# Probabilities and unpacking in three VectorE steps each, a new order of VectorE's work, and the down tiles' low part taken from PSUM by VectorE

**Profiler page.** The page is one execution under the profiler, slowest core; times in us unless marked ns, Lnnn a source line. Parts: engine busy times, 40 slices in busy tenths (PEclk is TensorE's granted clock), DMA queues, the critical chain, the costliest instruction groups (busy, mean ns, idle before and its releaser), DMA issues.

```text
span 342.4 us, 4391 instructions
## 1 busy us (share of the span) xinstructions
PE 321.8 (94%) x1508; PEld 259.4 (76%) x1508; DVE 227.5 (66%) x500; ACT 156.8 (46%) x290; POOL 132.8 (39%) x127
## 2 busy tenths in 40 slices
PE   6968977999959999999999999999999999999994
PEld 5738865687847888788778887788788888888883
DVE  4795889887975565776866657758755555455553
ACT  2243752666544646454344453453444354444441
POOL 6145547375745433332233333332233333333331
PEclk9996999899989999999999999999999999999999
DMA  8930140000000000000000000000000000000002
GB/s 196 286 103 0 56 158 3 0 1 3 0 0 0 2 0 2 0 2 2 0 0 33 0 31 0 2 1 0 3 0 31 33 0 0 3 0 0 33 0 92
DMA packets 10838, 9.20 MB, mean 27 GB/s; under 512 B 3328, under 2 KB 8768, under 8 KB 10816
## 3 DMA queue, kind: packets, MB, share of 16 engines
q1 hardware_dynamic: 8144, 8.33, 8.1%
q10 hardware_dynamic: 2576, 0.59, 0.8%
q0 software_dynamic: 96, 0.01, 0.0%
HBM read 6.82 MB, written 2.10 MB: 26 GB/s over the span
## 4 chain that ended last, share of the span: by engine, by line
PE 78%; DVE 14%; ACT 3%; issue 2%; POOL 1%; POOLq 0%; DVEq 0%
PE ring_ps L1074 47%; PE acc_ps L1108 22%; DVE act L801 2%; PE att_ps L986 2%; ACT act L553 1%; DVE act L807 1%; PE ring_ps L1066 1%; PE att_ps L1030 1%; DVE second L703 1%; PE ring_ps L931 1%; DVE act L795 1%; PE att_ps L1125 1%; DVE nibbles L775 1%; DVE first L706 1%; PE att_ps L976 1%
## 5 line engine op out<-in xcount | busy, mean ns | idle before, releaser
L411 POOL TENSOR_TENSOR act_lo<-act,act_hi 128x512 fp32r<-128x512 f32 x64 | 82.8, 1294 | 181.4 <-ACT act_hi L560 181.4
L1074 PE MATMUL ring_ps<-xt_hi,w_hi 128*128 128x512 f32 (+1 forms) x262 | 106.2, 405 | 4.0 <-DVE act L801 3.0
L1074 PE MATMUL ring_ps<-xt_lo,w_hi 128*128 128x512 f32 (+1 forms) x262 | 102.8, 392 | 0.0
L1074 PE MATMUL ring_ps<-xt_hi,w_lo 128*128 128x512 f32 (+1 forms) x262 | 102.4, 391 | 0.0
L549 ACT ACTIVATE act<-ring_ps 128x512 f32<-128x512 f32 x64 | 38.3, 599 | 110.0 <-PE ring_ps L1074 109.2
L801 DVE SCALAR_TENSOR_TENSOR act<-act,ring_ps 128x512 f32<-128x512 f32 x64 | 44.0, 688 | 47.2 <-ACT act L553 47.0
L795 DVE SCALAR_TENSOR_TENSOR act<-act,ring_ps 128x512 f32<-128x512 f32 x64 | 43.9, 686 | 40.0 <-ACT act L549 39.7
L1074 PEld LDWEIGHTS ring_ps<-xt_hi,w_hi 128*128 128x128 f32 x262 | 50.4, 193 | 15.6 <-issue 2.8
L1074 PEld LDWEIGHTS ring_ps<-xt_lo,w_hi 128*128 128x128 f32 x262 | 50.5, 193 | 10.3
L1074 PEld LDWEIGHTS ring_ps<-xt_hi,w_lo 128*128 128x128 f32 x262 | 50.6, 193 | 8.8
L553 ACT ACTIVATE act<-act 128x512 f32<-128x512 f32 x64 | 40.2, 631 | 31.5 <-DVE act L795 30.9
(11 more groups left out here) (107 smaller groups left out, 277.5 us busy)
## 6 DMA issues: line engine op xcount, KB each, us to landing
out_dram<-x_sb SPq DMA_DIRECT2D x8, 256.0 KB, 2.0
x_sb<-in_x_dram SPq DMA_DIRECT2D x1, 1024.0 KB, 7.5
packed<-L_ffn_gate_W_packed_dram SPq DMA_DIRECT2D x3, 256.0 KB, 2.8
packed<-n_L_ffn_up_W_packed_dram SPq DMA_DIRECT2D x3, 256.0 KB, 3.2
packed<-L_ffn_down_W_packed_dram SPq DMA_DIRECT2D x6, 128.0 KB, 3.8
ctx_sb<-in_ctx_dram SPq DMA_DIRECT2D x2, 384.0 KB, 7.2
x_sb<-in_x_dram SPq DMA_DIRECT2D x2, 256.0 KB, 4.2
x_sb<-in_x_dram SPq DMA_DIRECT2D x1, 512.0 KB, 5.6
```

Source lines behind the costliest of these rows:

```text
L411: pool.tensor_tensor(act_lo[:, s % RING, :], act[:, s % RING, :], act_hi[:, s % RING, :].bitcast(F32), ALU.subtract).then_inc(inter_lo, 1)
L1074: i = pe.matmul(into[:, tok], wt[:, n, w], xt[:, c % 2, k, tok], start=first, stop=(k, j) == last)
```

**Starting point.**

| what | value |
|---|---|
| time, median of 3 runs | 344.31 us (344.18 to 345.45) |
| profiled execution: its own time, its span | 344.26 us, 342.4 us |
| busy PE, DVE, ACT, POOL | 321.8, 227.5, 156.8, 132.8 us |
| chain that ended last: PE, DVE, ACT | 78%, 14%, 3% of the span |
| POOL subtraction for act_lo, x64 | 1294 ns each |
| DVE sum for probs, x8 | 920 ns each |

**Task.**

```python
# x: (8, 256, 256); ctx_2048: (8, 64, 256); MLP 2048; codes of 4 bits with a scale for each block of 32
def _L0_xattn_ref(token_states, set_states, desc_router, W_q, b_q, token_to_sets):
    q = einsum('bsd,ed->bse', token_states, W_q) + b_q
    scores = einsum('bse,ne->bsn', q, desc_router) * scale
    scores = where(mask[None], scores, -inf)          # mask: the token's own 4 sets of 64
    topk_vals, topk_idx = top_k(scores, 2)
    weights = softmax(scores with only the two kept)
    return einsum('bsn,bnd->bsd', weights, set_states)

def _L0_ffn_ref(x, gate_W_packed, ..., down_scales):
    Wg, Wu, Wd = dequant_nvfp4(...) of each           # two codes in a byte, low nibble first
    gate = xt @ Wg.T ; up = xt @ Wu.T
    inter = (tanh(0.798 * (gate + 0.0447 * gate**3)) * gate * 0.5 + gate * 0.5) * up
    return inter @ Wd.T

x = x + tanh(g_xattn) * _L0_xattn_ref(layernorm(x), ...)
x = x + tanh(g_ffn) * _L0_ffn_ref(layernorm(x), ...)
```

**Patch.** The probabilities: one comparison of the set numbers with the two best places, one multiplication with tanh weights of either sign (ScalarE makes both), one sum; the gate's half is applied in ScalarE's copy of the turned probabilities, and its factor is made by ScalarE. The unpacking: one shift, one shift with a mask over both nibbles, one mask with an or. The down tiles' low part is taken by VectorE straight from PSUM; ScalarE's second copy of the tile and GpSimd's subtraction go. The order of VectorE's and ScalarE's work, the steps of the next sequences' stages, the steps at which tiles are turned, and the rotation of the banks are changed. Parts left out of the diff are declarations and the same moves in the start.

```diff
-    def seq_begin(c):
-        return (1, 7) if c == 0 else (0, 6)
+    FIRST_STEPS = ((1, 1, 2, 3, 5, 6, 7, 8, 9, 10), (8, 9, 9, 10, 11, 12, 13, 14, 15, 15))
+    LATER_STEPS = ((0, 0, 1, 2, 3, 4, 5, 7, 8, 8), (6, 6, 7, 8, 9, 10, 11, 13, 14, 14))
...
         def tiles_after_gate(n):
-            return [tile_of(n + 2)] if n % 2 == 1 and 1 < n and n + 2 < UNITS else []
+            return [tile_of(n + 2)] if n > 1 and n + 2 < UNITS else []
 
         def tiles_after_up(n):
-            return ([down_tile_of(2)] if n == 2 else []) + ([tile_of(n + 2)] if n % 2 == 0 and 0 < n and n + 2 < UNITS else [])
+            return [down_tile_of(2)] if n == 2 else []
...
-        placed = 0
-        for s in range(2, STEPS):
...
-                place(what, placed % BANKS)
-                placed += 1
+        a, b, c, d = 0, 2, 1, 3
+        for s in range(2, UNITS, 2):
+            place(("gate", s), a)
+            for k in tiles_after_gate(s):
+                place(("tile", k), b)
+            place(("up", s), c)
+            for k in tiles_after_up(s):
+                place(("tile", k), d)
+            place(("gate", s + 1), d)
+            for k in tiles_after_gate(s + 1):
+                place(("tile", k), b)
+            place(("up", s + 1), a)
+            for k in tiles_after_down(s + 1):
+                place(("tile", k), c)
+            a, b, c, d = b, d, a, c
+        for s in range(UNITS, STEPS):
+            place(("gate", s), 2 * s % BANKS)
+            place(("up", s), (2 * s + 1) % BANKS)
...
-            def down_tile_low(r):
-
-                pool.wait_ge(down_full, r + 1)
-                full = w_nat[:, r % 2, 2 * GU:3 * GU].rearrange("p (v w) -> p v w", v=2)
-                pool.tensor_tensor(w_lo[:, 2 * r:2 * r + 2, GU:CODES], full,
-                                   w_hi[:, 2 * r:2 * r + 2, GU:CODES].bitcast(F32), ALU.subtract).then_inc(down_lo, 1)
...
-                sc.activation(w_nat[:, r % 2, 2 * GU:3 * GU], tile, ACT.Copy, scale=FP4_SHIFT).then_inc(down_full, 1)
...
-                sc.activation(lead_tanh[:, b % CB, :], lead[:, b % CB, :], ACT.Tanh, scale=-0.5).then_inc(lead_tanh_ready, 1)
+                for k, factor in enumerate((-0.5, 0.5)):
+                    i = sc.activation(lead_tanh[:, b % CB, :, k], lead[:, b % CB, :], ACT.Tanh, scale=factor)
+                i.then_inc(lead_tanh_ready, 1)
...
+                    for b in next_sequences(c, n, SCORE):
+                        x_t_out(b)
+                    for b in next_sequences(c, n, SPLIT_HI):
+                        ln2_high(b)
                     if s >= 2:
                         square(s)
                     if c == 0:
                         for k in tiles_after_gate(n):
                             tile_high(k)
-                    if s >= 1:
+                    elif s >= 1:
                         high_part(s - 1)
...
+                    if s >= 2:
+                        tanh(s)
+                    if c == 0 and s >= 1:
+                        high_part(s - 1)
...
-                mark(("top2_at", b), dve.tensor_copy(top2_at[:, q, :, :], top8_at[:, q, :, 0:2]))
+                mark(("picked", b), dve.tensor_tensor(
+                    picked[:, q], iota_i[:, :].unsqueeze(1).unsqueeze(1).to_broadcast([P, HALVES, 2, SETS]),
+                    top8_at[:, q, :, 0:2].unsqueeze(3).to_broadcast([P, HALVES, 2, SETS]), ALU.is_equal))
...
-                dve.tensor_scalar(w_second[:, q, :], lead_tanh[:, q, :], -1.0, half_gate[:, 1:2], ALU.add, ALU.mult)
-                dve.tensor_scalar(w_first[:, q, :], lead_tanh[:, q, :], 1.0, half_gate[:, 0:1],
-                                  ALU.add, ALU.mult).then_inc(weighed, 1)
-
-            def spread(b):
...
+                mark(("weighed", b), dve.scalar_tensor_tensor(
+                    picked[:, q], lead_tanh[:, q].unsqueeze(3).to_broadcast([P, HALVES, 2, SETS]), 1.0, picked[:, q],
+                    ALU.add, ALU.mult))
+                after(("weighed", b))
+                dve.tensor_tensor(probs[:, q, :, :], picked[:, q, :, 0], picked[:, q, :, 1], ALU.add).then_inc(probs_ready, 1)
...
+                    dve.tensor_scalar(code_bytes[:, r % 2, 0, :], code_bytes[:, r % 2, 1, :], 4, None,
+                                      ALU.logical_shift_left).then_inc(lined_up, 1)
...
+                    dve.tensor_scalar(magnitudes[:, :], both, 3, MAGNITUDES, ALU.logical_shift_right,
+                                      ALU.bitwise_and).then_inc(lined_up, 1)
...
+                    dve.scalar_tensor_tensor(code_bits[:, r % 2, :], both, SIGNS, magnitudes[:, :], ALU.bitwise_and,
+                                             ALU.bitwise_or).then_inc(unpacked, 1)
...
+            def down_tile_low(r):
+                dve.wait_ge(down_hi, r + 1)
+                dve.scalar_tensor_tensor(w_lo[:, 2 * r:2 * r + 2, GU:CODES],
+                                         bank_of("tile", 3 * r + 2).rearrange("p (v w) -> p v w", v=2), FP4_SHIFT,
+                                         w_hi[:, 2 * r:2 * r + 2, GU:CODES].bitcast(F32), ALU.mult,
+                                         ALU.subtract).then_inc(down_lo, 1)
...
             rows_low(1)
+            down_tile_low(0)
             update_stats(1)
...
-                    for b in next_sequences(c, n, SPLIT_LO):
-                        ln2_low(b)
-                    for b in next_sequences(c, n, ADD):
-                        add_attention(b)
-                        update_stats(b)
-                        update_variance(b)
-                    for b in next_sequences(c, n, CENTER):
-                        find_shift(b)
-                    for b in next_sequences(c, n, STATS_1):
-                        input_stats(b)
-                        input_variance(b)
+                    if c == 0 and n > 0:
+                        tiles_low(tiles_after_down(n - 1))
+                    if s >= 2:
+                        cubic(s)
+                    if c == 0:
+                        tiles_low(tiles_after_gate(n))
+
                     for b in next_sequences(c, n, PICK):
                         read_scores(b)
                         find_top(b)
                         find_lead(b)
                     for b in next_sequences(c, n, WEIGH):
                         find_where(b)
-                        weigh(b)
-                        spread(b)
-                    if c == 0 and n % 2 == 0 and n > 0 and n // 2 + 2 < PAIRS:
-                        for stage in range(3):
-                            unpack(n // 2 + 2, stage)
-                    if s >= 2:
-                        cubic(s)
-                    if c == 0:
-                        for u in rows_of(tiles_after_gate(n)):
-                            rows_low(u)
+                    for b in next_sequences(c, n, CENTER):
+                        find_shift(b)
+                    for b in next_sequences(c, n, SPLIT_LO):
+                        ln2_low(b)
                     if s >= 2:
                         gated_of(s)
                         inter_of(s)
                     if c == 0:
-                        for u in rows_of(tiles_after_up(n)):
-                            rows_low(u)
+                        tiles_low(tiles_after_up(n))
+                    for b in next_sequences(c, n, ADD):
+                        add_attention(b)
+                        update_stats(b)
+                        update_variance(b)
+                    for b in next_sequences(c, n, WEIGH):
+                        weigh(b)
+                    if c == 0 and n % 2 == 0 and n > 0 and n // 2 + 2 < PAIRS:
+                        for stage in range(3):
+                            unpack(n // 2 + 2, stage)
+                    for b in next_sequences(c, n, STATS_1):
+                        input_stats(b)
+                        input_variance(b)
...
-                    pe.wait_ge(down_full, j // 3 + 1)
+                    pe.wait_ge(down_lo, j // 3 + 1)
```

More of the change, by code:

```diff
@@ L21 @@
 GELU_SCALE = 0.7978845608028654
-LOW_NIBBLES = 0x0F0F0F0F
-CODE_BITS = 0x8E8E8E8E - (1 << 32)
+MAGNITUDES = 0x0E0E0E0E
+SIGNS = 0x80808080 - (1 << 32)
 FP4_SHIFT = 16384.0
@@ L69, in build_program @@
     assert KT == 2 and HALVES == 2 and UNITS == 16 and P == HALVES * SETS and down_packed.shape[0] == D
-    (STATS_1, SCORE, PICK, WEIGH, ATTEND, ADD, CENTER, SPLIT_HI, SPLIT_LO) = range(9)
-    def seq_begin(c):
-        return (1, 7) if c == 0 else (0, 6)
+    (TURN, STATS_1, SCORE, PICK, WEIGH, ATTEND, ADD, CENTER, SPLIT_HI, SPLIT_LO) = range(10)
+    FIRST_STEPS = ((1, 1, 2, 3, 5, 6, 7, 8, 9, 10), (8, 9, 9, 10, 11, 12, 13, 14, 15, 15))
+    LATER_STEPS = ((0, 0, 1, 2, 3, 4, 5, 7, 8, 8), (6, 6, 7, 8, 9, 10, 11, 13, 14, 14))
     AT_OUT = (12, 15)
@@ L113, in build_program @@
         gates = sb("gates", [P, 2])
-        half_gate = sb("half_gate", [P, 3])
+        half_gate = sb("half_gate", [P, 2])
         ident = sb("ident", [P, P])
@@ L131, in build_program @@
```

(103 more changed lines are left out.)

5 lines of the change are left out of this document (removed).

**After the run.** Run time went down by 2.4%.

The changed kernel takes 335.37 us (median of 4 runs, 333.77 to 336.62) against 344.25 us before: a ratio of 0.9755, with a 95% interval of 0.9718 to 0.9792. The profiled execution took 333.77 us, the fastest of the four, with a span of 332.0 us.

A forecast was written before the change was run, and what follows sets the result against it. From 30 to 105 us VectorE, working in order, was taken to set the pace, leaving TensorE about 10 us idle. Winning back 7 us, plus 0.5 us in the start, gave 344.3 - 7.5 = 336.8 us, range 332.5 to 343.0.

The forecast's parts named there:

- VectorE's load hardly falls. The gain must come from the order: First chunk: some 5.5 us of VectorE work goes, 4.8 us comes; cubic before, side work behind, the gated product gains.
- The chain seen around 92 us: Probabilities and unpacking stand ahead of the cubic; ScalarE waits 5.42 us for it, TensorE up to 3.4 us for the gated product.
- 1.5 us for a sequence: First chunk, VectorE: estimated saving from fewer probability steps and passes, for each of two sequences.
- 0.5 us each: Unpacking in the loop: estimated VectorE saving from dropping one of four passes, for each of five unpackings.
- The down tiles: First chunk: seven down tiles come onto VectorE at 0.68 us, 4.8 us in all.
- the way to a slower kernel that the prediction had named: VectorE stays the limit, the down tiles add 4.8 us, gate(s+1) waits for their bank: 347 us; slower had chance 0.11.
- the 347 us: Time given if VectorE stays the limit and the down tiles' 4.8 us come on top; slower had chance 0.11.
- About 10 us of idle time, and no more: From 30 to 105 us: the most TensorE idle time that could be won back.
- the 7 us forecast: From 30 to 105 us: 7 of TensorE's 10 us of idle time expected back.
- After 105 us: TensorE is busy without a gap (225 of 225 us), so VectorE work saved there gives nothing.
- The start: About 0.5 us gained: three steps shorten the chain, but down tile 0 now stands before the second normalisation.

**Why the prediction was right in its time and wrong in its reason.**

The time was right (336.8 us forecast, 335.37 us measured), the main reason was not.

**The main cause.** The kernel before ran many short VectorE passes over SBUF, and each could wait for the GpSimd operation that ran at the time, 1.05 to 1.33 us long. The change makes the probabilities of a sequence in three passes instead of eight, which saves their own length and some of the waiting. With the passes alone in the old kernel the time fell from 343.9 to 337.1 us (ratio 0.978), with the probabilities alone from 345.3 to 337.8 us (0.978). That a good part of a pass's price is GpSimd's shows in a run with all the old passes and GpSimd's two subtractions cut to an eighth of their columns: 331.4 us, with the sum of the probabilities at 0.31 us in the middle instead of 1.29 us.

**The step that failed** is "VectorE's load hardly falls. The gain must come from the order". The new order alone, in the old kernel, made it slower: 346.7 against 343.9 us (1.0045 to 1.0100). Beside the new passes it is worth about 2 us: taken back out of the changed kernel it left 337.1 us instead of 335.4. And with the low part of the down tiles on GpSimd the new order, tile steps and banks took 334.58 to 334.96 us in four runs, where the old ones took 335.76 to 337.58 us; what the tile steps and banks have of these 2.5 us is not shown. The traces tell why so little is left. From the square of step 0 to that of step 12 the changed kernel takes 61.3 us with the new order and 67.7 us with the old one, but from step 12 to the last it takes 228.5 instead of 224.2 us: the order gains 6.3 us and gives back 4.4. The chain seen around 92 us (cubic late, ScalarE idle, TensorE waiting) was there, but the waiting inside the passes ahead of the cubic was part of what made it long, not only their place. The profile before had said so: 1.32 us for a sum over 128 columns stood beside 0.68 us for an operation over 512, and the prediction read both as plain durations.

**What the passes saved.** The forecast gave 1.5 us for a sequence. By the costliest groups, all the passes that turn the best places into probabilities take 26.4 us for eight sequences before (3.2 + 2.9 + 1.8 + 5.9 + 5.2 + 7.4) and 12.6 us after (6.9 + 3.4 + 2.3): 1.7 us each, about as forecast. By the shortest durations of the same passes (2.0 us for a sequence before, 1.1 us after) the estimate is that half of this is their own length and half waiting. The unpacking fell from 14.4 to 13.1 us, 0.2 us each where 0.5 us had been given: its passes still wait (the shift with the mask takes 0.64 us in the mean and 0.36 us at the shortest). Some waiting only moved: the subtraction that finds the lead of the best score went from 0.19 to 0.55 us in the mean. So VectorE's load fell by 6.6 us in all (227.5 to 220.9), with the down tiles' 5.5 us in it.

**The down tiles** cost 0.686 us each as forecast, but not on the path: with them back on GpSimd the kernel took 334.6 us, with them on VectorE 335.4 us. One wait of 1.3 us for such a low part came, the mild form of the way to a slower kernel that the prediction had named; the 347 us did not.

**"About 10 us of idle time, and no more"** was too low a bound. TensorE's idle time from 30 to 105 us did fall by 7.5 us (10.2 to 2.6), close to the 7 us forecast; with the new passes alone it fell by 2.4 us, and with the old order put back in the changed kernel by 3.8 us, so that about half of it came with the order. But the granted clock in that stretch also rose from 0.95 to 1.00. Before, TensorE was busy for only 4.64 us of the 8 us from 90 to 98 us, and the granted clock was 0.87 in the next 2 us and 0.52, the level of 1.2 GHz, in the 3 us from 100 to 103 us. After, no such stretch of idle time is left, and the clock stays at 1.00. With the new passes alone, though, 4.69 of 8 us busy (51 to 59 us) brought no fall, so idle time alone does not tell when the clock falls. From the 0.05 of clock and the 64.8 us of work the estimate is that 3 us more were to be had than idle time alone.

**After 105 us** the forecast gave nothing, as TensorE is busy without a gap there. But with the new passes alone the squares of step 16 and of the last step lie 205.6 us apart, 206.5 before. In the trace before, weight loads of TensorE waited 1.7 us in four for the probabilities, while its matmuls showed no gap; with the new passes they do not. So about 1 us was to be had there.

**The start** gained 3.6 us in the traces and not 0.5 us. Some 1.8 us of that came from matmuls that ran faster before any changed operation, which is the execution's and not the change's; 0.8 us came from the first sequence's probabilities (11.90 to 15.48 us before, 10.10 to 12.88 us after, from the first scores to the end of the sum). A run with the start of before and only the order changed reached the first square 3.2 us earlier than the kernel before, so the 0.5 us can't be judged.

**What was given back.** After step 12 the lead of 14.1 us shrinks to 10.5 us. This is the order's: with the old order put back in the changed kernel, the steps from 12 to the last take 224.2 us, 0.7 us less than before, where the changed kernel takes 3.6 us more than before. Some 1.5 us of it are three waits of 0.5 us for the normalised sequence, one in each of the first three chunks, which ScalarE now normalises behind the tanh; they are not there with the old order. Which move costs the rest is not shown; some of it is only side work that now falls behind step 12.

**What to carry to other kernels.**

Compare a pass's duration with its shortest one of the same shape: where a small VectorE pass is 0.3 us at best and 1.3 us in the middle, it is probably waiting inside, and the number of such passes beside a busy GpSimd is a cost beside their elements. Then merge them, or shorten or move what GpSimd runs beside them, before their order is touched; here order alone made it worse, and beside the merged passes it gave some 2 us. And when idle time of TensorE is priced, look at the clock of the stretch behind it too.

**What the hardware showed that had not been expected.**

- A VectorE pass over two elements per partition took 0.22 us at the shortest and up to 1.34 us beside GpSimd; of two passes in a row (2.17 instead of 0.54 us) each waited anew: they ended at 55.45 and 56.46 us, GpSimd's operations at 55.40 and 56.41 us.
- VectorE's passes that read PSUM did not wait: the 192 of the gelu and the products took 0.673 to 0.691 us before, and 0.673 to 0.691 us with GpSimd's subtractions cut. This agrees with the Trainium skill, "SBUF — State Buffer", section "Who interferes with whom": a VectorE instruction with two SBUF inputs contends with a GpSimd instruction that reads SBUF, and one in a two-port mode contends with GpSimd; whoever issues first gets a shared pair of ports for the whole instruction, and the other blocks. The sum of the probabilities has two SBUF inputs (0.291 to 1.324 us); the gelu's passes have one. Which mode the passes with one input from SBUF ran in, as the 1.34 us one, no trace here shows.
- GpSimd seems to wait too, but less: its scaling of 128x512 took 1.05 us as a rule, and 1.37 us at 51.69 us in the run with the short subtractions, where an unpacking pass with its input twice from SBUF ran beside it.
